# The quantised product inside the last attention's tiles, and attention tables made in parts

### What does this kernel compute?

```python
def _L2_ffn_ref(x, weight, gamma, beta):
    ...
    xn = (x - mu) * rsqrt(var + EPS) * gamma + beta
    scale = maximum(max(abs(xn)), 1e-8) / 127.0          # over the whole tensor
    xq = round(clip(xn / scale, -127, 127)) * scale
    wq = alpha * sign(weight) * (abs(weight) > 0.7 * mean(abs(weight)))
    return einsum('bsi,oi->bso', xq, wq)

def _L3_xattn_ref(q, k, v, Wq, bq, Wk, bk, Wv, bv, Wo, bo):   # 16 heads of 16, 64 keys a batch
    qh, kh, vh = split(q @ Wq + bq), split(k @ Wk + bk), split(v @ Wv + bv)
    attn = softmax(qh @ kh.T / sqrt(16))
    return merge(attn @ vh) @ Wo + bo

x = x + _L2_xattn_ref(_layernorm(x), ctx, ...)
x = x + _L2_ffn_ref(_layernorm(x), weight, gamma, beta)
x = x + _L3_xattn_ref(_layernorm(x), ctx, ctx, ...)
x = x + _L3_ffn_ref(_layernorm(x), ...)
```

### What does the change do?

The stage `quantised_product` goes. A class `QuantisedProduct` gives the same work as steps of the last attention's lists: DVE rounds, POOL clips, ACT takes the magic number off again, PE transposes, ACT copies, PE multiplies, DVE adds. The attention's own steps move four slots back (`FIRST` is 4). The product's results stand in the free half of the first score bank, and its transposes in the end of the mix bank; the waits on `product.added` and `product.copied` keep them apart from the scores and the mix. In all three attentions DVE makes the tables of keys and values in four parts, at the end of slots 0 to 3, and only the steps that read them wait for them. In the third layer's attention the folding of two weight matrices on PE moves ahead of the tables.

```diff
-        FIRST = 1 if arrive and not ahead else 0
+        FIRST = QuantisedProduct.LAG if quantised else 1 if arrive and not ahead else 0
...
+        product = QuantisedProduct(k, sb, sem, *quantised, mix_bank) if quantised else None
+        v_bank = (ps[2], ps[3], ps[4], ps[5] if ahead else ps[7])
...
+                if product:
+                    product.spread_top(pe)
+                if diagonal:
+                    diagonal.fold(pe)
...
-                    diagonal.fold(pe)
-                pe.wait_ge(kv_set, KV)
...
+                    if t == 0 and diagonal:
+                        pe.wait_ge(kv_set, KV)
...
                 def score(t, q, _):
+                    if t == 0:
+                        pe.wait_ge(kv_set, KV)
                     pe.wait_ge(q_set, t * 2 + 2)
                     at_least(pe, shifted, t * 2)
+                    if product:
+                        pe.wait_ge(product.added, min(t + SCORE - 2, TILES))
...
                 def mix(t, q, _):
                     pe.wait_ge(p_copied, (t + 1) * HALVES)
                     at_least(pe, scaled, t * 2)
+                    if product:
+                        pe.wait_ge(product.copied, min(t + MIX - 1, TILES))
...
+                    def make_product(t, q, _):
+                        if t == 0:
+                            pe.wait_ge(kv_set, DC)
+                        at_least(pe, shifted, (t + 3 - SCORE) * 2)
+                        product.product(pe)(t, q, _)
+
+                    def turn_whole(t, q, _):
+                        at_least(pe, scaled, (t + 2 - MIX) * 2)
+                        product.turn(pe)(t, q, _)
+                    flat(([(3, make_product)] if product else [])
+                         + [(SCORE, score), (TURN, turn_h), (MIX, turn_p(0)), (OUT, turn_o)]
+                         + ([(2, turn_whole)] if product else []) + [(TURN, project_q)]
                          + [(MIX, turn_p(1))] * (HALVES - 1) + [(OUT, project_o), (MIX, mix)])
...
-                    flat([(FIRST, power)] + ([(0, arrival.add(pool))] if arrival else []) + [(TURN, add_bias)])
+                    flat([(FIRST, power)] + ([(0, arrival.add(pool))] if arrival else [])
+                         + ([(1, product.clip(pool))] if product else []) + [(TURN, add_bias)])
...
+                def make_tables(t, q, _):
+
+                    if t == 0:
+                        if diagonal:
+                            diagonal.fold_bias(dve)
...
+                    if t == 1:
+                        dve.wait_ge(kv_set, DC + 1)
+                        for b in range(B):
...
+                    if t == 2:
+                        for b in range(B):
+                            dve.wait_ge(kv_made, DC + b + 1)
+                            nc.vector.tensor_tensor(v[:, b * D:(b + 1) * D], v_bank[b][:, 0:D], bv, ALU.add).then_inc(kv_set, 1)
+                    if t == 3:
+                        dve.wait_ge(kv_set, DC + 1 + B * DC + B)
...
                 def stats(t, q, _):
-                    if arrival:
-                        dve.wait_ge(arrival.added, t + 1)
+                    if arrival or product:
+                        dve.wait_ge((arrival or product).added, t + 1)
...
+                         + [(0, diagonal.stats(dve)), (OUT, add), (0, make_tables)])
                 else:
-                    flat([(OUT, scale_heads), (SCORE, shift), (FIRST + 1, apply), (FIRST, stats), (OUT, add)])
+                    if product:
+                        product.find_scale(dve)
+                    flat([(OUT, scale_heads)] + ([(3, product.add(dve))] if product else [])
+                         + [(SCORE, shift), (FIRST + 1, apply), (FIRST, stats)] + ([(0, product.round(dve))] if product else [])
+                         + [(OUT, add), (0, make_tables)])
...
-                    flat([(TURN, copy_h), (MIX, copy_p(0)), (OUT, copy_o), (TURN, set_q)]
+                    flat([(TURN, copy_h), (MIX, copy_p(0))] + ([(1, product.make_whole(act))] if product else []) + [(OUT, copy_o)]
+                         + ([(2, product.copy(act))] if product else []) + [(TURN, set_q)]
                          + [(MIX, copy_p(1))] * (HALVES - 1) + [(SCORE, exponential)])
...
-def quantised_product(k, n_all, peak):
...
+class QuantisedProduct:
+    RING, LAG = 2, 4
+    MAGIC, QMAX = 1.5 * 2 ** 23, 127.0
+    def __init__(self, k, sb, sem, n_all, peak, turn_bank):
+        self.k, self.nc, self.n_all, self.peak = k, k.nc, n_all, peak
+        self.top, self.topT, self.scale = sb("top", [P, P]), sb("topT", [P, 1]), sb("scale", [P, 1])
+        self.inv, self.out_scale = sb("inv", [P, 1]), sb("out_scale", [P, 1])
+        self.n, self.whole, self.wholeT = sb("n", [P, 2 * D]), sb("whole", [P, 2 * D], BF16), sb("wholeT", [P, 2 * D], BF16)
+        self.turned_bank = turn_bank[:, 512 - P:512].bitcast(BF16)
+        self.product_bank = k.ps[0][:, D:2 * D]
+        self.chain, self.asked, self.given = sem("chain"), sem("asked"), sem("given")
+        self.rounded, self.clipped, self.made_whole = sem("rounded"), sem("clipped"), sem("made_whole")
+        self.turned, self.copied, self.made, self.added = sem("w_turned"), sem("w_copied"), sem("w_made"), sem("w_added")
+    def find_scale(self, dve):
+        nc, k, done = self.nc, self.k, [0]
+        def step(ins):
+            done[0] += 1
+            ins.then_inc(self.chain, 1)
+            dve.wait_ge(self.chain, done[0])
+        step(nc.vector.tensor_reduce(self.topT[:, :], self.peak[:, :], AX, ALU.max))
+        nc.vector.tensor_copy(self.top[:, :], self.topT[:, :].to_broadcast([P, P])).then_inc(self.asked, 1)
+        dve.wait_ge(self.given, 1)
+        step(nc.vector.tensor_reduce(self.scale[:, :], k.ps[6][:, 0:P], AX, ALU.max))
+        step(nc.vector.tensor_scalar(self.scale[:, :], self.scale[:, :], 1e-8, 1.0 / self.QMAX, ALU.max, ALU.mult))
+        step(nc.vector.reciprocal(self.inv[:, :], self.scale[:, :]))
+        step(nc.vector.tensor_tensor(self.out_scale[:, :], self.scale[:, :], k.alpha[:, :], ALU.mult))
+    def spread_top(self, pe):
+        pe.wait_ge(self.asked, 1)
+        self.nc.tensor.transpose(self.k.ps[6][:, 0:P], self.top[:, :], self.k.ident).then_inc(self.given, 1)
+    def round(self, dve):
+        def step(t, q, _):
+            at_least(dve, self.made_whole, t - 1)
+            self.nc.vector.tensor_scalar(self.n[:, q * D:(q + 1) * D], self.n_all[:, cols(t)], self.inv[:, :], self.MAGIC,
+                                         ALU.mult, ALU.add).then_inc(self.rounded, 1)
+        return step
+    def clip(self, pool):
+        def step(t, q, _):
+            part = self.n[:, q * D:(q + 1) * D]
+            pool.wait_ge(self.rounded, t + 1)
+            self.nc.gpsimd.tensor_scalar(part, part, self.MAGIC + self.QMAX, self.MAGIC - self.QMAX, ALU.min, ALU.max).then_inc(self.clipped, 1)
+        return step
+    def make_whole(self, act):
+        def step(t, q, _):
+            act.wait_ge(self.clipped, t + 1)
+            at_least(act, self.turned, t - 1)
+            self.nc.scalar.activation(self.whole[:, q * D:(q + 1) * D], self.n[:, q * D:(q + 1) * D], ACT.Copy,
+                                      bias=-self.MAGIC).then_inc(self.made_whole, 1)
+        return step
+    def turn(self, pe):
+        def step(t, q, _):
+            pe.wait_ge(self.made_whole, t + 1)
+            at_least(pe, self.copied, t)
+            for c in range(DC):
+                last = self.nc.tensor.transpose(self.turned_bank[:, c * P:(c + 1) * P],
+                                                self.whole[:, q * D + c * P:q * D + (c + 1) * P], self.k.ident16[:, :])
+            last.then_inc(self.turned, 1)
+        return step
+    def copy(self, act):
+        def step(t, q, _):
+            act.wait_ge(self.turned, t + 1)
+            at_least(act, self.made, t - 1)
+            self.nc.scalar.activation(self.wholeT[:, q * D:(q + 1) * D], self.turned_bank, ACT.Copy).then_inc(self.copied, 1)
+        return step
+    def product(self, pe):
+        def step(t, q, _):
+            pe.wait_ge(self.copied, t + 1)
+            at_least(pe, self.added, t)
+            for c in range(DC):
+                last = self.nc.tensor.matmul(self.product_bank, self.wholeT[:, q * D + c * P:q * D + (c + 1) * P],
+                                             self.k.tern[:, c * D:(c + 1) * D], start=(c == 0), stop=(c == DC - 1))
+            last.then_inc(self.made, 1)
+        return step
+    def add(self, dve):
+        x = self.k.x
+        def step(t, q, _):
+            dve.wait_ge(self.made, t + 1)
+            self.nc.vector.scalar_tensor_tensor(x[:, cols(t)], self.product_bank, self.out_scale[:, :], x[:, cols(t)],
+                                                ALU.mult, ALU.add).then_inc(self.added, 1)
+        return step
+def layer2_and_3(k):
     with ExitStack() as ctx:
...
         feed_forward(k, y, peak)
-        quantised_product(k, y, peak)
```

(85 more changed lines are left out.)

### Where does the old version spend its time?

One profiled execution on the slowest core, in us unless ns is written; L12 is line 12 of the kernel. 1 busy time (PEld: TensorE's weight loads), 2 busy tenths in 40 slices (PEclk: granted clock), 3 DMA queues, 4 the chain that ended last, 5 costly groups with the idle time before them and its releaser, 6 DMA issues. The chain is left out here.

```text
span 2156.7 us, 32695 instructions
## 1 busy us (share of the span) xinstructions
PE 1895.5 (88%) x11002; PEld 1371.6 (64%) x11002; DVE 1146.1 (53%) x3113; ACT 755.9 (35%) x1593; POOL 880.5 (41%) x1544
## 2 busy tenths in 40 slices
PE   7717999959998599999699979996699988999995
PEld 4404566648887599999588846663288873444442
DVE  6876774037774400000599725668767742454452
ACT  4612222215555222222244433331155532333341
POOL 5712433333334344443488556764022210133335
PEclk9958999969996599999799989998589988999998
DMA  9121232210001488887200000000000000011111
GB/s 304 40 103 40 97 119 71 71 34 24 24 12 50 172 331 319 333 322 263 83 26 26 1 1 1 1 0 1 0 2 2 2 11 20 20 46 44 30 37 43
DMA packets 59027, 168.42 MB, mean 78 GB/s; under 512 B 11181, under 2 KB 37293, under 8 KB 46125
## 3 DMA queue, kind: packets, MB, share of 16 engines
q0 software_dynamic: 18048, 100.42, 12.7%
q1 hardware_dynamic: 40814, 65.90, 9.7%
HBM read 144.27 MB, written 22.02 MB: 77 GB/s over the span
## 5 line engine op out<-in xcount | busy, mean ns | idle before, releaser
L615 PEld LDWEIGHTS banks<-h_vbd,h_pT 128*128 128x128 f32 x1280 | 154.4, 193 | 21.9 <-ACT h_pT L758 20.2
L615 PE MATMUL banks<-h_vbd,h_pT 128*128 128x34 f32 (+1 forms) x1280 | 159.8, 278 | 1.5 <-ACT h_pT L758 1.5
L1555 DVE COPY e_res<-banks 128x256 f32<-128x256 f32 x39 | 16.6, 425 | 271.2 <-PE banks L1517 264.4
L1509 PEld LDWEIGHTS banks<-e_rowsT,e_w 128*128 128x128 f32 x1248 | 147.4, 194 | 6.7 <-DMA e_w<-in_w2b 4.7
L1509 PE MATMUL banks<-e_rowsT,e_w 128*128 128x128 f32 x1248 | 147.7, 277 | 4.3 <-DMA e_w<-in_w2b 4.3
L1517 PE MATMUL banks<-e_w,e_hid 128*128 128x256 f32 x624 | 147.4, 379 | 0.0
L119 POOL TENSOR_TENSOR h_ln_rstd<-h_ln_mv,eps 128x1 f32<-128x1 f32 x64 | 12.2, 191 | 316.3 <-DVE h_ln_mv L114 316.3
L146 ACT ACTIVATE h_hT<-banks 128x256 f32<-128x256 f32 x96 | 36.9, 384 | 254.4 <-PE banks L141 254.4
L1101 PE MATMUL banks<-ae_rowsT,ae_w 128*128 128x512 f32 x256 | 123.2, 610 | 1.0 <-ACT ae_rowsT L1018 1.0
L1111 PE MATMUL banks<-ae_w,ae_hid 128*128 128x256 f32 x512 | 123.9, 385 | 0.0
L1884 PE MATMUL banks<-sec 128*128 128x512 f32 x256 | 120.8, 604 | 1.9 <-ACT sec L1846 1.9
(11 more groups left out here) (428 smaller groups left out, 4405.7 us busy)
## 6 DMA issues: line engine op xcount, KB each, us to landing
e_w<-in_w1b POOLq DMA_DIRECT2D x39, 1024.0 KB, 5.3
e_w<-in_w2b POOLq DMA_DIRECT2D x39, 1024.0 KB, 7.3
ae_w<-in_w1a SPq DMA_DIRECT2D x8, 1024.0 KB, 4.9
ae_w<-in_w2a SPq DMA_DIRECT2D x8, 1024.0 KB, 7.4
h_got<-expert_results SPq DMA_DIRECT2D x64, 128.0 KB, 2.0
ge_spread<-gates SPq DMA_DIRECT2D x16, 512.0 KB
x<-in_x SPq DMA_DIRECT2D x8, 512.0 KB, 6.1
normed_rows<-rows SPq DMA_DIRECT2D x8, 512.0 KB
```

What stands on the lines that cost most here:

```text
L615: last = nc.tensor.matmul(mix_bank[:, j * W:(j + 1) * W], pT[:, at:at + P], v4[:, t // TPB, j, :], start=True, stop=True)
L1509: last = nc.tensor.matmul(ps[1 + (t * BLOCKS + j) % 3][:, f % PER * P:(f % PER + 1) * P], w1s[:, at:at + P], rowsT[:, q * D + c * P:q * D ...
```

### How long did it take before?

| what | value |
|---|---|
| median of three runs | 2154.83 us |
| the profiled execution | 2158.41 us, span 2156.7 us, granted clock 0.915 |
| PE busy | 1895.5 us (88% of the span) |
| DVE busy | 1146.1 us (53%) |
| ACT busy | 755.9 us (35%) |
| POOL busy | 880.5 us (41%) |
| ACT copy of 128x256 (L146) | mean 384 ns |
| ACT copy of 128x512 (L758) | mean 598 ns |

### What happened to the run time?

The edit cost 4.7% of the run time.

The changed kernel takes 2257.43 us (median of four, 2254.36 to 2259.67) against 2154.52 us (2153.37 to 2158.25): the ratio of the runs is 1.0469, 95% interval 1.0451 to 1.0487 (the quotient of the two medians, 1.0478, lies inside it). It is slower by 103 us.

A forecast was written before the change was run, and what follows sets the result against it. TensorE was taken to bound the last attention's slot before (5.89 us), a ring of engines after. 123 + 2 - 34 - 6 = 85 us, plus 15 for the clock, gave 2255 us, slower, 8 in 10 between 2212 and 2305.

The forecast's parts named there:

- ring: Last attention, each slot: the engines' lists tie power, clip, make_whole, copies, mix and VectorE's next slot together; 11.0 us per slot.
- the first statistics 48 us earlier: Last attention's start: product stage and serial tables go; the scale and four slots with table parts take about 13 us.
- 14 us back while the extra slots fill: Ahead of the last attention's first mix: four extra slots fill more slowly, leaving the first mix some 34 us earlier.
- 6 us in the other two attentions: The other two attentions hide parts of their tables, saving 6 us.
- 11.0 us in about 24 slots: Last attention's slots: the chain around the engines takes 11.0 us, 5.1 more in about 24 slots, 123 us.
- 2 us for the other seven: Last attention's other slots: 0.3 us more for each, entered as 2 us in the sum.
- 15 for TensorE's clock: TensorE works little more than half of a slot, so its clock should fall now and then: 15 us more.
- From the mix's end to the statistics' end 5.4 us: Last attention's slot: 4.08 us before; the product's addition (0.48) comes in and the scores wait for it, about 5.4.
- the five terms: Slot of the last attention: statistics' end about 5.4, power 1.05, clip 0.7, ScalarE's five pieces about 2.1, mix 1.97 us.
- the 1.05 us for the power: GpSimd in the last attention's slot: the power comes until 1.05 us after the statistics.
- The wait of the scores: Last attention's slot: the scores wait for the product's addition (0.48 us), part of the about 5.4 us to the statistics' end.
- The named way to the other side: Clip and make_whole somehow run ahead of the statistics; a slot costs only the scores' wait, 7.2 us: about 2145 us.

### Why was the prediction right, and which of its terms were not?

The forecast was 2255 us, slower, in 2212 to 2305; measured were 2257.43 us.

**The cause.** The change is slow because it ties the engines into a ring once in each slot of the last attention. On GpSimd the clip of one tile stood behind the power of the layer norm of the tile three before it, which waits for VectorE's last statistics; ScalarE's conversion of the clipped tile stood ahead of the copies that the mix needs; and VectorE begins its next slot with that mix. A slot took 11.6 us instead of 5.9 in each of the 24 slots that hold both a clip and a mix, and first mix to last mix 325.3 us instead of 182.4. With nothing but the clip moved ahead of the power, the kernel took 2148.4 us instead of 2257.4, and that stretch 230.8 us. With the order on GpSimd left and the conversion moved behind the last of ScalarE's copies that the mix needs, it took 2148.4 us as well. (The kernel before took 2156.2 us beside the first of these runs and 2159.5 beside the second.) So the ring needs both of its halves, and opening either one ends it.

**What goes.** Forecast: the first statistics 48 us earlier because the product stage and the serial tables go; measured, 49.8 us. Forecast: 14 us back while the extra slots fill; 11.8 measured. Forecast: 6 us in the other two attentions; the trace shows 6.6 from the first attention's first table to the start of the scale (8.5 less the 1.9 that lie ahead of it), and by the first table's matmul the traces of the five kernels that differ from the change only in the last attention show 6.7 to 11, all against a single trace of the kernel before. With the tables alone in parts, in all three attentions, the kernel was 0.9951 of before.

**The slot.** Forecast: 11.0 us in about 24 slots where it had been 5.9, 123 us, with 2 us for the other seven and 15 for TensorE's clock: 140 us. Measured: (1803.97 - 1526.16) / 24 = 11.58 us by the start of the 25th mix and of the first, and 142.9 us more in all. The means of the parts in those 24 slots: the mix 2.25 us, from its end to the scores 1.29, the scores 1.10, from their end to the end of the statistics 3.41, from there to the clip 1.00, the clip 0.40, from its end to the next mix 2.12. At the higher clock the mix takes 1.97 and the scores 0.73, and the last part took 2.05 in 21 of the slots; with these the slot is 10.85 us. So the forecast of the chain was right to 0.2 us, but not in its terms. From the mix's end to the statistics' end 5.4 us were forecast, and 1.29, 0.73 and 3.41 give 5.43. The clip was forecast at 0.7 and took 0.40 (a GpSimd addition with two inputs takes 0.72, and was a poor stand-in for an operation with one). And the five terms as they were written add up to 11.2, not 11.0: the 1.05 us for the power are the way from the start of the statistics' last operation in the slot before the change (1609.46 to 1610.51), while from its end it is 0.87, with which the sum is 11.0; the changed kernel took 1.00. That these errors nearly cancel is luck.

**The wait of the scores.** The step that the scores wait for the product's addition, since both use the first score bank, held: TensorE waited 0.9 to 1.1 us there in each slot. The Trainium skill asks in "PSUM — Partial Sum Buffer", section "PSUM bank collisions raise a hardware error", that accesses by different engines be guarded by bank and 32-partition quadrant, or more simply by bank, and not by address. The kernel's semaphore on the addition does so for the first score bank, which is the wait seen here, and no run here shows what would come without it. It is a second cost beside the ring. With the product made just ahead of the mix and the ring left closed the kernel took 2224.9 us; with that and the clip moved ahead, 2098.0 us, 0.9737 of before. The named way to the other side, slots of 7.2 us and 2145 us if the clip ran ahead of the statistics, is what moving the clip gave: 2148.4 us, with 7.3 us in most slots and 8.9 in six of 24, where the clock fell.

**The clock.** That it would fall was right: it was 0.77 of full from 1550 to 1800 us, and 0.99 in the same attention of the kernel before (1575 to 1750 us). The forecast took this from the sparse product stage of the kernel before, where it was 0.50 (1500 to 1540 us). Its 15 us were a guess. By the parts above, 11.58 less 10.85 in 24 slots is about 17 us, an estimate, so the guess came out near. Of the 142.9 us, by the same estimate, some 118 are the length of the ring at the higher clock (24 slots of 10.85 are 260.4; before, the first 24 took 1715.58 - 1572.71 = 142.87), 17 the clock within these slots, and 8 the other seven slots. The forecast had 123, 15 and 2. Of the 8, the slot behind the last clip has 5.7: it still took 11.6 us, with its mix at 3.47. How little such a guess holds was seen with the clip done four times over: 1.45 us more in each slot was expected to cost 40 us and cost 78, with the clock at 0.62 from 1532 to 1894 us.

**What stays open.** No run held the clock up while the ring was closed, so the share of the clock is worked out from one trace and not shown by an experiment. Nor was it tested why six of 24 slots fell to the lower clock with the ring open.

### What carries over to other kernels?

Where every engine runs a fixed list of steps in a slot, look for a ring: follow each new step to the step ahead of it in its list and to what that one waits for, and if the walk comes back to its start within one slot, its whole length is the time of a slot, whatever the engines' busy shares say. A step whose input is ready since the last slot belongs ahead of those that wait for this slot's results; a step whose result is needed only in the next slot belongs behind those that this slot's last engine waits for. Add a new product to an idle gap of TensorE and not to the slot's head, but open the ring first: the late product alone still left the kernel at 2224.9 us, the early clip alone brought 2148.4, and both turned a loss of 103 us into a gain of some 58 with the same work.

### What did the runs show of the hardware that was not expected?

A longer wait in the ring was paid for about twice: 1.45 us more of GpSimd work in a slot made first mix to last mix 397.2 us (1532.29 to 1929.52) instead of 325.3, 71.9 us where 24 x 1.45 = 35 was the added work. The granted clock in stretches of 50 us from 1550 us on was 0.60 to 0.67 there, and 0.74 to 0.80 in the change. The Trainium skill describes in "TensorE: Matmul & The Clock Gate", section "HAM oscillation — how this bites in real kernels", a loop whose waits, there for a DMA, slow the clock again on every pass. The run with the longer clip agrees, with waits for other engines: each of its first 24 mixes took 3.36 to 3.63 us. In the change the clock fell in some passes only, and the same mix took 1.97 us in most and 3.47 in others.

The gain of the two edits together was more than expected: making the product late gave 27.6 us between first and last mix with the ring closed, but 47.0 with it open (230.8 to 183.8). With it open the clock went from 0.93 to 1.00, and the slots of 8.9 us were gone; with it closed the clock stayed at 0.80 (1526 to 1790 us), and about every second mix took 3.1 us or more.

A GpSimd `tensor_scalar` over 128x256 took 0.40 us and a `tensor_tensor` with two inputs of that size 0.72 us, in one slot of the change.
